# Twelve small buffers for scores, double buffers for rows and weights, and LayerNorm rows transposed on TensorE

## The edit

The rooms for scores go from 4 to 8: rooms 4 to 7 lie where fT of the last chunk will be, and in the last chunk four rooms (8 to 11) in the projection weights' place take over from them. Rows of x get a fourth buffer from tile 11 on. The staging buffers of the ternary weight and of its quantised form are doubled; its two passes start one chunk earlier. The DMA transposes of the normalised rows of chunks 2 to 7 (24 transfers) are taken out, and TensorE packs those rows instead, tiles 8 to 31: in chunks 1 to 6 a pack of the next chunk's rows stands behind each of the projections 3, 4, 6 and 7 (counted from 0). The read-back of the ternary weight moves behind the first two transposes of probabilities.

```diff
@@ -52,6 +51,22 @@
 N_SC = len(SCORES)
+N_EARLY = N_SC - len(score_groups(NCH - 1))
+SLOT = [(i + 4) % 8 for i in range(N_EARLY)]
+SLOT += [(8, 9, 10, 11, 0, 1, 2, 3)[i % 8] for i in range(N_SC - N_EARLY)]
+USES = [SLOT[:i].count(SLOT[i]) for i in range(N_SC)]
+OLDER = [max((k for k in range(i) if SLOT[k] == SLOT[i]), default=None)
+         for i in range(N_SC)]
+def newest(upto):
+    return [max(k for k in range(upto + 1) if SLOT[k] == r)
+            for r in sorted(set(SLOT[:upto + 1]))]
 def width(I, cc):
     return P * (min(I, 4 * cc + 3) - 4 * cc + 1)
...
@@ -74,7 +89,7 @@
-TSEQ = [("x", s) for s in range(8)] + [("f", s) for s in range(28, 32)]
+TSEQ = [("x", s) for s in range(NST)] + [("f", s) for s in range(28, 32)]
 TSEQ += [("o", 31)]
 TNO = numbered(TSEQ)
 F_PACK_AT = {(31, 2): 28, (31, 4): 29, (31, 6): 30, (30, 1): 31}
...
@@ -94,9 +109,9 @@
          5: range(13, 20), 6: range(20, 28)}
 N_FDMA = 28
 F_AT = {c: spread(list(F_DMA[c]), c) for c in F_DMA}
-ABS_AT = {2: spread([0, 1, 2, 3], 2), 3: spread([4, 5, 6, 7], 3)}
-SCALE_AT = score_groups(4)[1]
-Q_AT = {4: spread([0, 1, 2], 4), 5: spread([3, 4, 5], 5), 6: spread([6, 7], 6)}
+ABS_AT = {1: spread([0, 1, 2], 1), 2: spread([3, 4, 5, 6, 7], 2)}
+SCALE_AT = score_groups(3)[0]
+Q_AT = {3: spread([0, 1, 2], 3), 4: spread([3, 4, 5], 4), 5: spread([6, 7], 5)}
 ORD = [31, 30]
...
@@ -152,16 +167,23 @@
                for i in range(NH)]
         xe = [at(R_F + (6 + 2 * i) * 2 * KiB, D, F32, f"xe{i}")
               for i in range(5)]
-        fst = at(R_F + 28 * 2 * KiB, D, F32, "fst")
-        qst = at(R_F + 30 * 2 * KiB, D, BF16, "qst")
+        fst = [at(chunk_room(6) + i * 4 * KiB, D, F32, f"fst{i}")
+               for i in range(2)]
+        qst = [at(R_F + (30 + i) * 2 * KiB, D, BF16, f"qst{i}")
+               for i in range(2)]
         WT = at(R_WT, NH * D, BF16, "WT")
         cmax = at(R_CM, S, F32, "cmax")
         ln1T = [at(R_LT + i * 8 * KiB, NH * 512, BF16, f"ln1T{i}")
                 for i in range(2)]
         xb = [at(R_XB + i * 4 * KiB, D, F32, f"xb{i}") for i in range(3)]
+        xb += [at(R_F + 28 * 2 * KiB, D, F32, "xb3")]
         lnb = [at(R_LN + i * 2 * KiB, D, BF16, f"lnb{i}") for i in range(3)]
         ering = [at(R_ER + i * 2 * KiB, 512, F32, f"er{i}")
-                 for i in range(NER)]
+                 for i in range(4)]
+        ering += [at(chunk_room(7) + i * 2 * KiB, 512, F32, f"er{4 + i}")
+                  for i in range(4)]
+        ering += [at(R_WT + i * 2 * KiB, 512, F32, f"er{8 + i}")
+                  for i in range(4)]
         fband2 = at(R_ER, BWID, F32, "band2")
...
@@ -248,18 +269,15 @@
         def x_slot(s):
-            return s if s < 8 else (s - 8) % 3
+            return s if s < 8 else (s - 8) % 4
         def x_no(s):
-            return 16 if s < 8 else 16 * ((s - 8) // 3 + (2 if s >= 8 else 1))
+            return 16 if s < 8 else 16 * ((s - 8) // 4 + 2)
         def xbuf(s):
             if s < 3:
                 return xb[s]
...
@@ -487,17 +504,18 @@
                                       -0.5).then_inc(v_scale, 1)
             def quant(c):
-                eng.wait_ge(d_ft, 16 * (NH + c + 1))
+                w, q = fst[c % 2], qst[c % 2]
                 if c == 0:
                     scale_out()
                     eng.wait_ge(v_scale, 3)
-                else:
-                    eng.wait_ge(d_qs, 16 * c)
-                eng.tensor_scalar(qst[:, :], fst[:, :], col(NHTH), None,
+                eng.wait_ge(d_ft[c % 2], two_no(NH + c))
+                if c >= 2:
+                    eng.wait_ge(d_qs[c % 2], two_no(c - 2))
+                eng.tensor_scalar(q[:, :], w[:, :], col(NHTH), None,
                                   ALU.is_lt).then_inc(v_lt, 1)
                 eng.wait_ge(v_lt, c + 1)
-                eng.scalar_tensor_tensor(qst[:, :], fst[:, :], col(HTH),
-                                         qst[:, :], ALU.is_gt,
+                eng.scalar_tensor_tensor(q[:, :], w[:, :], col(HTH),
+                                         q[:, :], ALU.is_gt,
                                          ALU.subtract).then_inc(v_wq, 1)
...
@@ -646,13 +664,17 @@
                 src = bank[6 + t % 2][:, :].bitcast(BF16)
                 eng.wait_ge(p_tr, t)
                 if kind == "x":
-                    dst = ln1T[s // 4].rearrange("p (c x) -> p c x", c=NH)[
+                    dst = ln1T[s // 4 % 2].rearrange("p (c x) -> p c x", c=NH)[
                         :, :, (s % 4) * P:(s % 4 + 1) * P]
+                    if s >= 8:
+                        eng.wait_ge(p_fT, proj_no(s // 4 - 2))
                     src = src.rearrange("p (c x) -> p c x", c=NH)
                 elif kind == "f":
                     dst = f_sb[:, s * D:(s + 1) * D]
                     if s == 28:
-                        eng.wait_ge(d_qs, 16 * NH)
+                        eng.wait_ge(v_ap, NST)
+                        for k in range(2):
+                            eng.wait_ge(d_qs[k], two_no(NH - 2 + k))
                 else:
                     dst = ln2T[s % 2][:, :]
                     eng.wait_ge(p_ff, half_no(s - 2, 1))
...
@@ -665,6 +687,14 @@
                 eng.wait_ge(p_fT, i + 1)
                 if i == 0:
                     eng.wait_ge(d_b, 16)
+                if (tiles[0], h) == (24, 0):
+                    eng.wait_ge(v_wq, NH)
+                if (tiles[0], h) == (28, 0):
+                    for k in newest(N_EARLY - 1):
+                        if SLOT[k] >= 4:
+                            eng.wait_ge(d_er[SLOT[k]], er_no(k))
+                            eng.wait_ge(v_rm, k + 1)
+                            eng.wait_ge(v_cm, CM_NO[SCORES[k]])
                 eng.activation(
                     fT4[:, tiles[0]:tiles[0] + n, h, :],
                     bank[4 + i % 2][:, 0:n * P].rearrange(
...
@@ -677,17 +707,18 @@
                 eng.wait_ge(p_er, i + 1)
                 if i == 0:
                     eng.wait_ge(v_band, 5)
-                if i >= NER:
-                    old = SCORES[i - NER]
-                    eng.wait_ge(d_er[i % NER], er_no(i - NER))
-                    eng.wait_ge(v_rm, i - NER + 1)
-                    if old in CM_NO:
-                        eng.wait_ge(v_cm, CM_NO[old])
+                k = OLDER[i]
+                if k is not None:
+                    eng.wait_ge(d_er[SLOT[k]], er_no(k))
+                    eng.wait_ge(v_rm, k + 1)
+                    if SCORES[k] in CM_NO:
+                        eng.wait_ge(v_cm, CM_NO[SCORES[k]])
                 eng.copy(er_dst(g), bank[i % 4][:, 0:width(*g)]).then_inc(a_er, 1)
             def absum(c):
-                eng.wait_ge(d_ft, 16 * (c + 1))
-                eng.activation(fst[:, :], fst[:, :], AF.Abs, bias=col(ZERO),
+                w = fst[c % 2]
+                eng.wait_ge(d_ft[c % 2], two_no(c))
+                eng.activation(w[:, :], w[:, :], AF.Abs, bias=col(ZERO),
                                scale=1.0,
                                accum_out=col(ABS8 + c)).then_inc(a_abs, 1)
...
@@ -800,6 +829,8 @@
                     project(u, h)
                     if c < NCH - 1 and h in (0, 1, 4, 5):
                         rstd(s + {0: 0, 1: 1, 4: 2, 5: 3}[h])
+                    if c < NCH - 1 and h in (3, 4, 6, 7):
+                        pack_out("x", s + {3: 0, 4: 1, 6: 2, 7: 3}[h])
                 for g in score_groups(c):
                     score(g)
                     for k in ABS_AT.get(c, {}).get(g, []):
...
@@ -845,6 +876,8 @@
                     eng.wait_ge(a_te, t - 2)
                 if t == 1:
                     eng.wait_ge(v_id, 2)
+                if (kind, s) == ("x", 20):
+                    eng.wait_ge(v_scale, 1)
                 if kind == "x":
                     eng.wait_ge(v_ap, s + 1)
                     srcs = [lnb[s % 3][:, j * P:(j + 1) * P] for j in range(NH)]
...
@@ -875,11 +908,7 @@
                 if i >= 2:
                     eng.wait_ge(a_fT, i - 1)
                 if h == 0:
-                    if c < 2:
-                        eng.wait_ge(a_te, TNO[("x", tiles[-1])])
-                    else:
-                        for s in tiles[1:]:
-                            eng.wait_ge(d_lt[s % 3], lt_no(s))
+                    eng.wait_ge(a_te, TNO[("x", tiles[-1])])
                 for dc in range(NH):
                     inst = eng.matmul(
                         bk[:, 0:n], WT[:, h * D + dc * P:h * D + (dc + 1) * P],
...
@@ -993,10 +1022,13 @@
             for c in range(1, NCH):
                 for h in range(NH):
                     project(UNITS_OF[c][-1], h)
+                    if c < NCH - 1 and h in (3, 4, 6, 7):
+                        pack("x", 4 * c + 4 + {3: 0, 4: 1, 6: 2, 7: 3}[h])
                 for g in score_groups(c):
                     score(g)
                     if g == SCALE_AT:
                         eng.wait_ge(v_tot, 2)
+                        eng.wait_ge(a_te, TNO[("x", 19)])
```

(91 more changed lines are left out.)

## What the kernel has to compute

```python
x = L0_attn_x                              # (8, 4096, 1024) float32
n = layernorm(x)                           # eps 1e-5, no affine
f = einsum('bsd,hd->bsh', n, W) + b        # W (1024, 1024)
e = einsum('bih,bjh->bij', f, f) + distance_bias
                                           # clip(|i-j|, 0, 10) * 0.01
x = x + einsum('bij,bjh->bih', softmax(e), f)
scale = max(mean(abs(w)), 1e-5)            # w (1024, 1024)
w_t = clip(round(w / scale), -1, 1)        # ternary weight
x = x + einsum('bsi,oi->bso', layernorm(x), w_t * scale)
```

## Baseline

| | before |
|---|---|
| median of 3 runs | 1015.34 us (1013.76 to 1016.63) |
| the profiled execution's own time | 1011.17 us |
| span in the trace, slowest core (8 cores: 998.6 to 1009.6) | 1009.6 us |
| TensorE busy | 943.9 us (93%) |
| VectorE busy | 537.9 us (53%) |
| ScalarE busy | 309.8 us (31%) |
| GpSimd busy | 240.7 us (24%) |
| HBM traffic, read and written | 167 GB/s over the span |

### Profiler output for the unedited kernel

One profiled execution on the slowest core, in us unless ns is written; L12 is line 12 of the kernel. 1 busy time (PEld: TensorE's weight loads), 2 busy tenths in 40 slices (PEclk: granted clock), 3 DMA queues, 4 the chain that ended last, 5 costly groups with the idle time before them and its releaser, 6 DMA issues.

```text
span 1009.6 us, 14980 instructions; the slowest of 8 cores (998.6 to 1009.6 us)
## 1 busy us (share of the span) xinstructions
PE 943.9 (93%) x4636; PEld 452.9 (45%) x4636; DVE 537.9 (53%) x878; ACT 309.8 (31%) x477; POOL 240.7 (24%) x304
## 2 busy tenths in 40 slices
PE   6987798889989998879999999999999999999997
PEld 6743343434434443434444444444444444444443
DVE  5655556585868645645354544545453544435332
ACT  4633444334233342413330322223132313222110
POOL 4110211121303212203321331333132223314210
PEclk9999898999989998999999999999999999999999
DMA  8477787798967545999899798879899887978331
GB/s 275 148 185 178 212 232 183 186 265 183 246 174 210 179 170 197 224 274 246 260 249 225 191 273 201 229 209 257 209 219 241 222 241 186 263 194 200 93 84 63
DMA packets 254398, 208.88 MB, mean 207 GB/s; under 512 B 161776, under 2 KB 225648, under 8 KB 252016
## 3 DMA queue, kind: packets, MB, share of 16 engines
q1 hardware_dynamic: 174976, 106.20, 45.7%
q10 hardware_dynamic: 68592, 67.11, 22.8%
q0 software_dynamic: 10752, 34.61, 9.4%
HBM read 115.35 MB, written 53.48 MB: 167 GB/s over the span
## 4 chain that ended last, share of the span: by engine, by line
PE 71%; DMA 15%; DVE 5%; issue 5%; ACT 2%; SPq 1%; ACTq 0%; DVEq 0%; POOL 0%; POOLq 0%
PE pb L1034 42%; PE pb L953 11%; DMA escr<-er 10%; PE pb L901 9%; PE pb L884 7%; DMA eB<-escr 2%; DMA fst<-ft 2%; DVE cmax L434 1%; ACT er L686 1%; DMA xe<-x 1%; DMA xb<-x 1%; DVE st L367 1%; DVE st L368 1%; SPq L1065 0%; PE pb L862 0%
## 5 line engine op out<-in xcount | busy, mean ns | idle before, releaser
L901 PE MATMUL pb<-fT 128*128 128x512 bf16 (+3 forms) x1152 | 240.7, 369 | 12.4 <-ACT er L686 8.0
L1034 PE MATMUL pb<-f,pTb 128*128 128x512 bf16 x1024 | 230.0, 380 | 0.0
L1034 PE MATMUL pb<-f,pTa 128*128 128x512 bf16 x1024 | 230.0, 380 | 0.0
L901 PEld LDWEIGHTS pb<-fT 128*128 128x128 bf16 x1152 | 112.0, 100 | 134.6 <-issue 25.0
L578 DVE SCALAR_TENSOR_TENSOR o<-pb,st,xres 128x512 f32<-128x512 f32 x64 | 48.1, 751 | 203.7 <-PE pb L1034 201.6
L314 POOL DMA_DIRECT2D escr<-er x144 | 77.7, 541 | 328.9 <-ACT er L686 222.6
L1034 PEld LDWEIGHTS pb<-f,pTb 128*128 128x128 bf16 x1024 | 100.7, 99 | 118.1 <-issue 1.9
L1034 PEld LDWEIGHTS pb<-f,pTa 128*128 128x128 bf16 x1024 | 100.6, 99 | 118.0 <-issue 1.5
L884 PE MATMUL pb<-ln1T,WT 128*128 128x512 bf16 (+1 forms) x640 | 123.1, 352 | 19.8 <-ACT fT L668 19.2
L427 DVE TENSOR_REDUCE rm<-er 128x1 f32<-128x512 f32 (+2 forms) x144 | 91.8, 639 | 78.8 <-ACT er L686 74.1
L686 ACT COPY er<-pb 128x512 f32<-128x512 f32 (+2 forms) x144 | 77.9, 549 | 150.3 <-PE pb L901 73.3
(11 more groups left out here) (80 smaller groups left out, 459.1 us busy)
## 6 DMA issues: line engine op xcount, KB each, us to landing
escr<-er POOLq DMA_DIRECT2D x120, 256.0 KB, 4.1
xres<-x SPq DMA_DIRECT2D x32, 512.0 KB, 6.8
out<-outb SPq DMA_DIRECT2D x32, 512.0 KB, 4.5
xb<-x SPq DMA_DIRECT2D x27, 512.0 KB, 5.2
fst<-ft SPq DMA_DIRECT2D x16, 512.0 KB, 4.9
wst<-wt SPq DMA_DIRECT2D x8, 512.0 KB, 13.0
eB<-escr ACTq DMA_DIRECT2D x2, 1984.0 KB, 14.8
eB<-escr ACTq DMA_DIRECT2D x2, 1920.0 KB, 17.5
```

The source lines that it names most:

```text
L901: inst = eng.matmul(bk[:, 0:n].rearrange("p (a x) -> p a x", x=P), fT4[:, I, h, :], fT4[:, 4 * cc:4 * cc + n // P, h, :], start=(h == 0), ...
L1034: inst = eng.matmul(bank[2 * (t % 2) + nb][:, :], pT[t % 2][:, j * P:(j + 1) * P], f_sb[:, j * D + nb * 512:j * D + (nb + 1) * 512], start ...
```

## A guess before measuring

TensorE was taken to set the pace. The terms -33 - 2 + 18.6 + 3 gave about -13.4 us, from 1015.3 to 1002 us, range 986 to 1013 us.

## Timing with the edit

The kernel now needs 1.3% less time.

The changed kernel took 1001.54 us (median of 4, 998.89 to 1002.63) against 1014.55 us; the ratio is 0.9873, with a 95% interval of 0.9835 to 0.9911. The profiled execution took 998.89 us, with a span of 997.3 us.

A forecast was written before the change was run, and what follows sets the result against it.

The forecast's parts named there:

- The rooms cover the store latency: Score stores, 50 to 288 us: a store takes 7.9 us; four rooms cover 7 us of latency, eight cover 14.
- Some 33 of 46 us of lost TensorE time come back in the chunks before the last: Projections and scores, 50 to 288 us: of 34 us idle and about 12 us lost to clock, 33 us return.
- Packs cost 18.6 us, 0.78 each: TensorE, first phase: 24 new packs of eight transposes add about 18.6 us, all on the path.
- New waits at packs, 3 us: TensorE at packs: normalised rows queue on VectorE behind the last scores, adding 3 us of waits.
- the strongest other way, 20 us of them: About 2 us waiting for VectorE's rows at each of ten packs, half of 46 us back: 1031 us; slower 0.10.
- The last chunk gives 2 us more: Last chunk's projections and scores: its waits for evictions may give back 2 us more.
- The second phase is left alone: From 455 us on, TensorE multiplies probabilities and rows without a gap; the change leaves this alone, no term.

## Review

### Why the total came out right although its terms did not

**The main cause** is the fourth buffer for rows of x, with the second buffers for the weight and its earlier passes: they alone bring the whole gain. With these alone (four rooms, DMA transposes, read-back in its old place) the kernel took 1008.5 us where the one before took 1018.3 and the changed kernel 1015.3 us on the same chip; on the die whose clock was undisturbed it was 989.0 against 1005.3 us, a gain of 16.3 us, and the changed kernel stood at 993.4 there. With the fourth buffer for x taken out of it again this die took 1001.2 us (999.8 in the executions at the same clock), and the other die 1011.8 instead of 1002.2 us: 10 to 12 us are the fourth buffer's. VectorE had waited 20 to 24 us between 50 and 330 us for rows, at the head of each chunk's normalisation, and the score work behind it in VectorE's order waited too; with the buffer that wait is gone on all eight cores. ScalarE's 13 to 20 us of standing at weight loads are gone too, for 4 to 6 us on the undisturbed die and nothing on the other. That the wait for rows reaches TensorE through VectorE's order of work is argued from the program; that the buffer takes wait and time away is measured. The fourth buffer was not taken out of the changed kernel itself.

**The total** was forecast at 1002 us and came out at 1001.5, well inside the forecast range of 986 to 1013 us. That it fits so closely is luck: two misses of about 16 us each, of opposite sign, cancel. Its steps:

- *The rooms cover the store latency and, named first beside the buffers, bring most of the first phase's gain.* This is the step whose mechanism failed. The forecast took ScalarE's 58.7 us of waits for stores as the main cause of TensorE's idle time. With the buffers alone ScalarE still waited 17 to 42 us for stores between 50 and 330 us on the eight cores (28 to 48 us before), and the kernel was 4.4 us faster than the changed one on the undisturbed die. On another chip the eight rooms, set against four with DMA transposes in both, gave 5.0 us on the undisturbed die and nothing on the die with the lower clock. In the changed kernel the rooms are needed all the same: with four rooms and all else kept the gain was gone (ratio to the kernel before 1.0007), so they pay for the packs and the late read-back.
- *Some 33 of 46 us of lost TensorE time come back in the chunks before the last.* The size held. The last chunk's projections started 22.4 us earlier with 24 packs of 0.44 us before them, so 22.4 + 10.6 = 33 us came back. In the stretch that took 238 us and then 217, the idle time fell from 34 to 11 us and the granted clock rose from 0.95 to 0.98.
- *Packs cost 18.6 us, 0.78 each.* This term was sized too high: a pack added 0.44 us between two projections, 24 of them 10.6 us. The estimate added the busy time of two groups of records that overlap: each group's last transpose is shown with 0.22 us, while the next work already runs. The Trainium skill, page "TensorE: Matmul & The Clock Gate", section "Part 4: PE-mode transpose", gives about 275 ns for one 128x128 bf16 transpose in a kernel. The record of one lasts 223 ns here, which is near it, but eight in a row added 440 ns, 55 ns each, so a single one's duration does not price a stream of them. Against the kernel with DMA transposes instead, packs cost 8.4 us with four rooms and 3.3 us with eight on the undisturbed die.
- *New waits at packs, 3 us; the strongest other way, 20 us of them.* The rows were ready: 0.9 us in all.
- *The last chunk gives 2 us more.* It gave about 7: the column load behind its scores started 29.2 us earlier, where its projections had started 22.4 us earlier. So the first phase was 29 us shorter, where the terms forecast for it add up to 13.4 us.
- *The second phase is left alone.* This was the term put at nothing, and it cost about 16 us: the next row block, which needs the score column of tile 0, started only 12.8 us earlier. TensorE waited 16.95 us for that column's maxima instead of 3.10 us.

**Where the 16 us went.** Before, on the eight cores, the column load started 26 to 31 us behind the large score load ahead of it; in the changed kernel it is 23 us. The last stores, two transposes of probabilities (63 blocks of 128x128) and these loads fall into that time, at a DMA share of 1.14 to 1.23 between 380 and 420 us, where it was 0.90 to 0.98 between 400 and 440 us before. The column load, which took 18 to 20 us on the cores of the kernel before, then takes 27 to 40 us; in the kernels with four rooms it took 17 to 20 us wherever it was on the chain, with one exception (33.6 us). The column is issued by ScalarE, and it is slow where SyncE's second transpose takes 6 to 22 us to issue instead of about 5, again with the one exception. The Trainium skill, page "DMA: Bandwidth & Descriptors", section "Issuing engines are not separate DMA queues", says that transfers issued by different engines run on the same 16 DMA engines and interleave; the traces agree, in that these two go slow together. Holding the read-back of the ternary weight until the column had landed took only 4 to 6 us off it, and the time showed no gain (8.6 us below before on that chip's undisturbed die, where the changed kernel was 11.9 below on another chip's), so the read-back is the smaller part. That the eight rooms bring it is shown: with DMA transposes and the late read-back, on one chip, going from four rooms to eight alone took the second transpose from 4.7 to 5.2 us to 6.2 to 21.8 us on all eight cores. By which route they do it stays open, and so does what lets 4 of 40 cores with eight rooms escape (19 us instead of 25 to 40), and which of the transfers is the one in the way.

### What to carry to other kernels

The longest wait in the list of an engine that is off the path does not say what its removal brings: ask which wait delays the first work of a stage, here the rows that VectorE has to normalise before the next chunk can start, and try the cheapest buffer for that one first. Take each part out of the whole, and also try it alone: the rooms looked like the cause when taken out, but the buffers did as well without them. When a stage is made faster, look at the first large transfer behind it and at all that is issued in the same 20 to 30 us, since what used to be spread out now meets. Price a short burst on TensorE by the distance between its neighbours in the chain, not by the sum of its records.

### What the runs showed of the hardware

- Two cores of one execution, with the same program and shapes (DMA transposes, eight rooms), loaded a score column of 1984 KB in 19.26 and in 36.38 us. Of the 60 such loads that lay on a core's chain, 23 took 16.8 to 20.2 us and 37 took 24.9 to 39.7 us, and none lay between.
- Eight 128x128 bf16 transposes between matmuls took 0.44 us of TensorE's time. The granted clock was 1.00, its upper level (2.4 GHz), in the 56 us without idle time that hold four such bursts.
- The gain depended on the chip: the changed kernel took 1001.5 us (1014.6 before) where its cores had a granted clock of about 0.98, and 1015.3 us (1018.3 before) on a chip whose die 0 was at about 0.956. There the gain was 11.9 us on the other die and 2.4 us on die 0.
